# Convolution and Fourier phase of an eight-core hybrid network: image read channels first, normalisation folded into the mixed convolution kernels, PSUM halves divided by role

**Profile.** How to read it: one execution, slowest core, us unless ns; L and a number is a source line. 1 busy time by engine, 2 the same in 40 slices (tenths; PEclk the granted TensorE clock), 3 DMA queues, 4 the chain that set the end, 5 groups by cost and what they waited for, 6 DMA issues and landing times. The chain is left out here.

```text
span 2096.6 us, 41212 instructions; the slowest of 8 cores (2082.0 to 2096.6 us)
## 1 busy us (share of the span) xinstructions
PE 1849.9 (88%) x17512; PEld 1080.9 (52%) x17512; DVE 1290.9 (62%) x2477; ACT 1140.2 (54%) x1422; POOL 588.6 (28%) x462
## 2 busy tenths in 40 slices
PE   4899999999999966999999999996838998469998
PEld 2566666566666542343333333332412454469996
DVE  3677877877877754777777777773138672432332
ACT  2455555555555534777887887885311556252332
POOL 2033443333343242434444444442031101200000
PEclk9899999999999987999999999998755999568999
DMA  3000011100011000000000000000042321300002
GB/s 91 16 22 22 22 26 28 29 24 22 22 27 27 11 21 27 21 26 11 16 16 11 16 16 11 16 11 4 0 87 42 57 48 22 84 3 2 2 2 45
DMA packets 113646, 52.72 MB, mean 25 GB/s; under 512 B 103288, under 2 KB 105848, under 8 KB 112424
## 3 DMA queue, kind: packets, MB, share of 16 engines
q1 hardware_dynamic: 113460, 50.05, 10.5%
HBM read 34.20 MB, written 15.83 MB: 24 GB/s over the span
## 5 line engine op out<-in xcount | busy, mean ns | idle before, releaser
L1200 ACT ACTIVATE b_e<-b_scores,b_k 128x1024 f32<-128x1024 f32 x256 | 270.7, 1108 | 153.0 <-PE b_scores L1124 151.7
L1124 PE MATMUL b_scores<-b_qa,b_ka 64*128 64x512 f32 x1024 | 256.2, 619 | 2.3 <-DVE b_k L1266 2.3
L1209 ACT ACTIVATE b_e<-b_e 128x2048 f32<-128x2048 f32 x128 | 244.7, 1911 | 10.9 <-issue 0.7
L1131 PE MATMUL b_attn<-b_e,b_xn 128*64 128x512 f32 x1024 | 247.9, 605 | 1.5 <-ACT b_e L1209 1.5
L2598 DVE COPY g_filt<-g_made 128x512 f32<-128x512 f32 x64 | 67.0, 1048 | 152.2 <-PE g_made L2554 152.2
L997 POOL TENSOR_TENSOR b_st<-b_st,b_minus_half 128x8 f32<-128x8 f32 x64 | 105.0, 1641 | 179.5 <-DVE b_st L1234 179.5
L1131 PEld LDWEIGHTS b_attn<-b_e,b_xn 128*64 128x64 f32 x1024 | 62.1, 136 | 172.0 <-issue 128.7
L1124 PEld LDWEIGHTS b_scores<-b_qa,b_ka 64*128 64x128 f32 x1024 | 88.6, 187 | 110.1 <-issue 101.1
L2598 ACT COPY g_filt<-g_made 128x512 f32<-128x512 f32 x64 | 66.9, 1046 | 140.6 <-PE g_made L2554 140.6
L2554 PE MATMUL g_made<-w_psi,w_mats 128*128 128x128 f32 x1024 | 135.1, 288 | 0.0
L331 PE MATMUL a_ps<-a_image,a_big 128*64 128x512 f32 (+1 forms) x512 | 127.9, 617 | 6.2 <-DVE a_big L730 6.1
(11 more groups left out here) (340 smaller groups left out, 3913.0 us busy)
## 6 DMA issues: line engine op xcount, KB each, us to landing
a_xn<-x_dram SPq DMA_DIRECT2D x256, 32.0 KB
x_scratch<-a_x SPq DMA_DIRECT2D x32, 256.0 KB, 2.9
b_x2in<-x_scratch SPq DMA_DIRECT2D x32, 256.0 KB, 2.6
bounce_scratch<-c_parts SPq DMA_DIRECT2D x8, 384.0 KB, 4.2
c_qs<-bounce_scratch SPq DMA_DIRECT2D x24, 128.0 KB, 5.2
f_m_in<-stu_m_dram SPq DMA_DIRECT2D x4, 560.0 KB
c_ks<-bounce_scratch SPq DMA_DIRECT2D x4, 384.0 KB, 8.2
a_mix_w<-mix_w_dram SPq DMA_DIRECT2D x1, 1024.0 KB, 8.3
```

What stands on the lines that cost most here:

```text
L1124: t = pe.matmul(scores[:, kb % 2, h * HT:(h + 1) * HT], ka[rows, m % 2, kb * P:(kb + 1) * P], qa[rows, m % 2, :], start=True, stop=True)
L1131: t = pe.matmul(attn[h * C:(h + 1) * C, m % 2, :], xn[:, m % 3, token_block(kb), :], e2[:, kb % 4, h * HT:(h + 1) * HT], start=(kb == 0), ...
L1200: act.activation(e1[:, kb % 4], scores[:, kb % 2], ACT.Exp, bias=k2[:, m % 2, kb * 32:kb * 32 + 1]).then_inc(S["e1"], 1)
L1209: act.activation(e2[:, pair], e1[:, pair], ACT.Exp).then_inc(S["e2"], 2)
```

**Starting point.**

- time, median of 3 runs: 2101.85 us (2091.97 to 2191.09)
- profiled execution: 2098.34 us; span 2096.6 us on the slowest core, 2082.0 to 2096.6 us over the cores
- busy in the span: PE 1849.9 us (88%), DVE 1290.9 (62%), ACT 1140.2 (54%), POOL 588.6 (28%)
- 100 to 200 us: PE busy 94.17 us, DVE 78.23, ACT 56.59, POOL 31.79, granted clock 1.00
- 400 to 500 us: PE busy 94.60 us, DVE 74.58, ACT 50.86, POOL 38.16, granted clock 1.00
- 0 to 40 us: PE busy 14.71 us, DMA busy share 0.42, 112 GB/s

**Task.**

```python
def _gn(v, G=32, eps=1e-5):                 # groups of 2 channels, over all pixels
    m, s = mean(v, group), var(v, group)
    return (v - m) / sqrt(s + eps)

def _L0_conv_ref(x, ...):
    pool = mean(x, axis=(1, 2))
    attention = softmax(relu(pool @ reduction_kernel) @ attention_kernel / 30, axis=-1)
    w_mixed = einsum('bk,khwio->bhwio', attention, conv_kernels)     # 4 kernels, 3 x 3
    y = conv3x3_same(x, w_mixed) + (attention @ bias)[:, None, None, :]
    return relu(batch_norm(y))

def _L1_conv_ref(x, w1, w2, ...):
    xy = irfft(pad(einsum('bixy,ioy->boxy', rfft(x, width)[..., :16], w1)))
    xx = irfft(pad(einsum('bixy,iox->boxy', rfft(x, height)[..., :16, :], w2)))
    h1 = relu((xx + xy) @ ff_w0 + ff_b0)                             # 64 -> 256
    return layer_norm(h1 @ ff_w1 + ff_b1) * ln_g + ln_b              # 256 -> 64

x = x + _L0_conv_ref(_gn(x), ...)
x = x + _L1_conv_ref(_gn(x), ...)
...
```

**Patch.** The host now gives x in three layouts: channels first (`xc`), channels first with a border (`xp`), and pixels first (`x`, now contiguous per partition). Two copies of the raw padded image are loaded straight to the image tile; the transposes of x, the writing of images from PSUM and the copy moved by one column are gone. The normalisation's scale is multiplied into the mixed kernels, its shift goes through the sum of taps into the bias, and the border is filled with the group's mean. Statistics come from the channels-first tile, with two small matmuls for the means of channel pairs. The third row of the kernel becomes half-row matmuls, the lower rows for one sample and the upper for the other. `ps0` is the Fourier and feed-forward's, `ps1` the convolution's. The two inverse transforms are added in PSUM, so that `xt` holds the two halves of the pixels on the two halves of the partitions, and the first feed-forward product runs on 64 rows for each half. The centring of the layer norm goes into the weights `w1` and bias, the last matmul becomes a transpose, and ScalarE evicts it. Kernels are mixed two pairs ahead, `x1` has three pairs of slots.

```diff
...
         ln_b = sb("ln_b", [P, C])
         minus_half = sb("minus_half", [P, NT])
 
-
-        xn = sb("xn", [P, G, NT, 2, C])
-        image = sb("image", [P, G, 34, 34])
-        image_x = sb("image_x", [P, G, 34, 33])
+        xr = sb("xr", [P, G, NT, C])
+        xs = sb("xs", [P, 2, T])
+        image = sb("image", [P, G, PAD, PAD])
+        mixed_w = sb("mixed_w", [P, 2, 3 * COLUMNS])
 
...
             def load(q, e):
-                for s in range(2):
-                    rows = d["x"][q * 2 + s].rearrange("(jj j yp) x c -> jj yp j x c", jj=4, yp=2)
-                    for n in range(NT):
-                        sp.dma_start(xn[:, 2 * e + s, n, 0, :], rows[n // 2, n % 2]).then_inc(x_loaded[2 * e + s], 16)
+                sp.dma_start(xs[:, e, :], d["xc"][q * 2:q * 2 + 2].rearrange("s c t -> (s c) t")).then_inc(xs_loaded[e], 16)
+                for s in range(2):
+                    slot = 2 * e + s
+                    flat = image[:, slot].rearrange("p y x -> p (y x)")
+                    for half in range(2):
+                        sp.dma_start(flat[half * C:(half + 1) * C], d["xp"][q * 2 + s][:, half * PAD:half * PAD + PAD * PAD])\
+                            .then_inc(image_loaded[slot], 16)
+                for s in range(2):
+                    sp.dma_start(xr[:, 2 * e + s], d["x"][q * 2 + s].rearrange("p (n c) -> p n c", c=C)).then_inc(x_loaded[2 * e + s], 16)
 
...
+            def group_means(q, e):
+
+                pe.wait_ge(S["grouped"], q + 1)
+                pe.matmul(ps1[:, 0, 512:516], pair_mean.ap(), group[:, e, 0:4], start=True, stop=True)
+                pe.matmul(ps1[:, 0, 516:518], pair_diff.ap(), group[:, e, 0:4:2], start=True, stop=True).then_inc(S["group_mm"], 1)
 
...
             def attention(q, e):
 
-                pe.wait_ge(S["pooled"], q + 1)
-                for s in range(2):
-                    pe.wait_ge(S["img_act"], q * 2 + (s + 1))
-                    pe.wait_ge(S["img_dve"], q * 2 + (s + 1))
-
-                    pe.matmul(ps0[:, s, 512:512 + KERNELS], st[0:C, 2 * e + s, 0, 23:24].broadcast_to([C, P]), red.ap(),
-                              start=True, stop=True).then_inc(S["att_mm"], 1)
+                pe.wait_ge(S["norm1"], q + 1)
+                for s in range(2):
+                    pe.matmul(ps1[:, 0, s * KERNELS:(s + 1) * KERNELS], st[0:C, 2 * e + s, 0, 23:24].broadcast_to([C, P]), red.ap(),
+                              start=True, stop=True)
+                for k in range(KERNELS):
+                    for half in range(2):
+                        m = pe.matmul(ps1[half * C:(half + 1) * C, 1, 2 * k:2 * k + 2], tap_sum[:, k, :], st[:, 2 * e:2 * e + 2, 0, 22],
+                                      start=True, stop=True)
+                m.then_inc(S["att_mm"], 1)
 
...
             def convolution(q, e, s):
 
-                pe.wait_ge(S["w_ready"], q * 2 + (s + 1))
-                pe.wait_ge(S["img_x"], q * 2 + (s + 1))
-                for t in range(TAP_GROUPS):
-                    rows = slice(0, C) if t == 4 else slice(0, P)
+                pe.wait_ge(S["w_ready"], q * 3 + (s + 1))
+                pe.wait_ge(S["border"], q * 2 + (s + 1))
+                for t in range(3):
                     for yp in range(2):
-
-                        if t < 3:
-                            src = image[rows, 2 * e + s, yp:yp + SIDE:2, t:t + SIDE]
-                        elif t == 3:
-                            src = image_x[rows, 2 * e + s, yp + 1:yp + 1 + SIDE:2, 0:SIDE]
-                        else:
-                            src = image[rows, 2 * e + s, yp + 2:yp + 1 + SIDE:2, 2:2 + SIDE]
-                        m = pe.matmul(ps0[yp * C:(yp + 1) * C, s, 0:512], big[rows, 2 * e + s, t * C:(t + 1) * C],
-                                      src, start=(t == 0), stop=(t == TAP_GROUPS - 1))
+                        pe.matmul(ps1[yp * C:(yp + 1) * C, s, 0:512], mixed_w[:, e, s * COLUMNS + t * C:s * COLUMNS + (t + 1) * C],
+                                  image[:, 2 * e + s, yp:yp + SIDE:2, t:t + SIDE], start=(t == 0), stop=False)
+
+            def last_row(q, e):
+
+                pe.wait_ge(S["w_ready"], q * 3 + 3)
+                for t in range(3):
+                    for yp in range(2):
+                        for s in range(2):
+                            rows, first = slice(s * C, (s + 1) * C), yp + 2 - s
+                            m = pe.matmul(ps1[yp * C:(yp + 1) * C, s, 0:512], mixed_w[rows, e, 2 * COLUMNS + t * C:2 * COLUMNS + (t + 1) * C],
+                                          image[rows, 2 * e + s, first:first + SIDE - 1:2, t:t + SIDE], start=False, stop=(t == 2))
                 m.then_inc(S["conv"], 1)
 
...
-                                          start=True, stop=True)
+                            n = half * (NT // 2) + i
+                            pe.matmul(ps0[half * C:(half + 1) * C, s, i * P:(i + 1) * P], ft[:, slot, 0, n * C:(n + 1) * C], inv_w.ap(),
+                                      start=(i == 0), stop=False, skip_group_check=True)
+                    for g in range(NT):
+                        for half in range(2):
+                            out = ps0[half * C:(half + 1) * C, s, 0:512].rearrange("p (q g x) -> p g q x", g=8, x=4)
+                            m = pe.matmul(out[:, g], ft[:, slot, 1, g * C:(g + 1) * C], inv_h[:, half * C:(half + 1) * C],
+                                          start=False, stop=(g == NT - 1), skip_group_check=True)
                     m.then_inc(S["inv"], 1)
 
...
             def hidden(q, e, hh):
 
                 for s in range(2):
-                    for engine in ("act", "dve"):
-                        pe.wait_ge(S[f"ht_{engine}" if hh == 0 else f"h_{engine}0"], q * 2 + (s + 1))
+                    if hh == 0:
+                        pe.wait_ge(S["ht_dve" if s else "ht_act"], q + 1)
+                    else:
+                        for engine in ("act", "dve"):
+                            pe.wait_ge(S[f"h_{engine}0"], q * 2 + (s + 1))
                     for half in range(2):
-                        m = pe.matmul(ps1[:, s, half * 512:(half + 1) * 512], w0[:, hh * P:(hh + 1) * P],
-                                      xt[:, 2 * e + s, half * 512:(half + 1) * 512], start=True, stop=True)
+                        rows = slice(half * C, (half + 1) * C)
+                        m = pe.matmul(ps0[:, s, half * 512:(half + 1) * 512], w0[rows, hh * P:(hh + 1) * P],
+                                      xt[rows, 2 * e + s, 0:512], start=True, stop=True)
...
                         pe.wait_ge(S[f"h_{engine}1"], q * 2 + (s + 1))
                     for hh in range(2):
                         for half in range(2):
-                            m = pe.matmul(ps1[half * C:(half + 1) * C, s, 0:512], w1[:, hh, :],
+                            m = pe.matmul(ps0[half * C:(half + 1) * C, s, 512:1024], w1[:, hh, :],
                                           big[:, 2 * e + s, hh * T + half * 512:hh * T + (half + 1) * 512],
                                           start=(hh == 0), stop=(hh == 1))
...
@@ -439,79 +431,87 @@
                 for s in range(2):
                     pe.wait_ge(S["ff_b"], q * 2 + (s + 1))
                     for cb in range(4):
-                        m = pe.matmul(ps1[:, s, 512 + cb * P:512 + (cb + 1) * P], ft[:, 2 * e + s, 0, cb * P:(cb + 1) * P], centring.ap(),
-                                      start=True, stop=True)
+                        m = pe.transpose(ps1[:, s, 512 + cb * P:512 + (cb + 1) * P], ft[:, 2 * e + s, 0, cb * P:(cb + 1) * P], ident.ap())
                     m.then_inc(S["ff_t"], 1)
 
...
-            def step(q, e, more):
-                width_spectra(q, e, more)
-                height_spectra(q, e)
+            def step(q, e):
+                more, start = q + 1 < PAIRS, q + 2 < PAIRS
+                width_spectra(q, e)
+                height_transposes(q, e)
+                pe.wait_ge(S["x1_stats"], q * 4 + 4)
                 if q:
                     out_transposes(q - 1, 1 - e)
+                height_spectra(q, e)
+                if more:
+                    convolution(q + 1, 1 - e, 0)
                 mixing(q, 0)
-                if q:
-
-                    pe.wait_ge(S["centred"], q * 2)
                 mixing(q, 1)
                 if more:
-                    convolution(q + 1, 1 - e, 0)
+                    convolution(q + 1, 1 - e, 1)
                 spectra_transposes(q, e)
+                if start:
+                    if q:
+                        pe.wait_ge(S["centred"], q * 2)
+                    group_means(q + 2, e)
                 if more:
-                    convolution(q + 1, 1 - e, 1)
+                    last_row(q + 1, 1 - e)
                 inverse(q, e)
                 if more:
+                    if start:
+                        pe.wait_ge(S["var1"], q + 3)
+                    elif q:
+                        pe.wait_ge(S["centred"], q * 2)
```

(222 more changed lines are left out.)

358 lines of the change are left out of this document (162 added, 196 removed).

**Outcome.** Change in run time: -6.2%.

| | before | after |
|---|---|---|
| time, median | 2101.85 us (2091.97 to 2191.09) | 1963.17 us (1962.04 to 1979.88) |
| span of the profiled execution, slowest core | 2096.6 us | 1960.2 us |
| one step of the pipeline (mean of 10 and 11 steps) | 45.20 us | 36.38 us |
| transposes of `x1` for pair 0 begin | 56.40 us | 53.75 us |
| first load of the next phase | 786.4 us | 652.0 us |

The ratio of the mean times is 0.938 (95% interval 0.929 to 0.947); it and the times of the experiments leave out the executions in which the four cores of a die, half of the chip, ran longer at a lower granted clock. The time lies under the 2030 us that were forecast, and under the range that began at 1985 us. The whole difference was made in the phase that the diff touches: its successor begins 134.4 us earlier, and the span is 136.4 us shorter.

The account below looks back on a forecast made before the run. TensorE was taken as the limit of the first 740 us. Saving 6.4 us a step less 1.3 given back, fifteen steps at 5.1 us make 77 us; with the prologue's 7 us, 2100 - 70 = 2030 us, range 1985 to 2090.

Parts of the forecast that it names:

- TensorE as the limit: First 740 us: TensorE, busy 94% at a full granted clock, was taken to set the 45.2 us step.
- Row halves side by side: Half-row matmuls on TensorE: the two row halves overlap, -6.4 us a step; without it +0.3 us; overlap taken as likelier.
- TensorE's work saved: Pipeline step: sum of TensorE's terms, -6.4 us a step with overlap of row halves.
- The centring: Layer norm's centring product on TensorE: half of it leaves, since a transpose is one instruction, 1.0 us a step.
- the transposes of x: TensorE, each step: the transposes of x leave, 1.91 us.
- the feed-forward product: First feed-forward product, 7.2 us a step on TensorE: would take half if row halves overlap.
- the small matmuls: New small matmuls on TensorE: an estimated cost of 0.6 us a step.
- the convolution: Convolution on TensorE: 9.4 us becomes 5.6 us of full instructions plus 6.5 us of half-row ones, or half that with overlap.
- the waits: TensorE's waits for normalised spectra and feed-forward evictions: expected to grow, so 1.3 us a step was given back.
- kernel mixing in one block: VectorE, before the next pair's statistics: mixing (three products 3.71 us) in one block lengthens the wait for the spectra.
- The prologue: Before the first step: about twice the bytes are loaded, perhaps 7 us later.
- The way to the other side: Row halves run one after another, TensorE saves nothing, and the kernel-mixing block and longer prologue make it 2115 us.

**Why the prediction was right about the direction and too cautious about the size.**

The kernel went from a median of 2101.85 to one of 1963.17 us (ratio of the means 0.938) because a step of the 16-step pipeline, which TensorE limits, fell from 45.20 to 36.38 us. Of the 8.8 us, 6.3 come from matmuls on the two row halves of the array (64 rows each) running at the same time: with these kept apart everywhere, in the last row of the convolution and in the first feed-forward product, the step took 42.70 us and the kernel 2056 us. The remaining 2.5 us are other work taken from TensorE, and waits that are gone.

- **TensorE as the limit: right.** With the first feed-forward product put back on full rows the step took 39.76 us, +3.38, against 3.22 us by which TensorE's own time for it had shrunk: what this product costs TensorE, it costs the step.
- **Row halves side by side: right, and it was the condition of the forecast.** Eight instructions of the feed-forward product take 1.99 us instead of 3.60. The 24 half-row instructions of the convolution take 2.85 us, and twice that when a full-array matmul stands between the two samples' halves. The Trainium skill, page "TensorEngine Tiling (Array Packing)", section "Key Properties", says that different tiles can do weight loads and matmuls in parallel; the trace agrees, with 0.12 us an instruction for four tiles (2.85 over 24) and 0.24 for two (2.84 over 12). A half-row instruction is thus not cheap by itself: alone on its row half it costs the 0.24 us of one on all 128 rows (12 in 2.82 us before). For the feed-forward product the overlap is inferred from this; no run queued its two halves apart.
- **TensorE's work saved: 6.4 us a step forecast, 6.7 measured** (the 8.8 less 2.06 us of waits). The centring was sized right (1.02 us against 1.0). The rest agrees partly by luck: the transposes of x gave 1.74 us instead of 1.91 and the feed-forward product 3.22 instead of 3.6, and the small matmuls cost 0.94 us more instead of the estimated 0.6; against that the convolution gave 1.12 us instead of 0.5, and 0.58 us of small differences elsewhere were not forecast.
- **The term that was mis-sized: the waits.** The prediction gave 1.3 us a step back, a figure for which it named no row, because it thought that kernel mixing in one block would lengthen the wait for the normalised spectra and that the feed-forward would wait for its evictions. Instead the waits fell by 2.06 us, from 2.69 to 0.63: an error of 3.4 us, 50 us over fifteen steps, most of the gap between 2030 and 1963 us. Two things were missed.
  - The order of the work. The convolution of the first sample now stands between the height spectra and the mixing, 2.7 us of work for TensorE just where it had waited 1.52 us. With that convolution alone put back behind the mixing TensorE waited 2.48 us there, and a step took 38.95 us, or 40.50 where the granted clock fell as well. Before the change the two waits for the spectra had been 2.00 us together, so the spectra did come later against TensorE's work, as forecast, by about 0.5 us (its cause was not tried), and the convolution hid it. From the code, and not tried: before the change this place was barred, since the convolution wrote to the part of `ps0` that held the width spectra until ScalarE had read them; `ps1` gives it room of its own.
  - The length of the block of kernel mixing. It was read off a row in which three products took 3.71 us, 1.24 each. Nine products of the new kind (192 columns instead of 320) take 3.80 us, 0.42 each; what this is worth of the 3.4 us was not tried. In the kernel before, three of the same 320-column products took 1.71 us some microseconds earlier, in a stretch where GpSimd was idle, and 3.71 us in one where it worked. Here are the two for VectorE, and then GpSimd's next work, in the timelines of the kernel before:

```profile
298.72 1.71 DVE L730 SCALAR_TENSOR_TENSOR a_big<-a_conv_w,a_sm,a_big 128x320 f32<-128x320 f32 x3
303.67 3.71 DVE L730 SCALAR_TENSOR_TENSOR a_big<-a_conv_w,a_sm,a_big 128x320 f32<-128x320 f32 x3
```

```profile
301.31 1.64 POOL L257 TENSOR_TENSOR a_ln<-a_ln,a_minus_half 128x8 f32<-128x8 f32 x1 [7.74 <-DVE a_ln L808]
303.02 1.04 POOL L260 TENSOR_TENSOR a_ft<-a_ft,a_ln 128x512 f32<-128x512 f32 x1
304.14 1.39 POOL L260 TENSOR_TENSOR a_ft<-a_ft,a_ln_g 128x512 f32<-128x512 f32 x1
```

  And the block in the kernel after, with GpSimd idle until 318.23 us:

```profile
309.25 3.80 DVE L713 SCALAR_TENSOR_TENSOR a_mixed_w<-a_conv_w,a_sm,a_mixed_w 128x192 f32<-128x192 f32 x9
...
318.23 0.70 POOL L244 TENSOR_TENSOR a_st<-a_st,a_minus_half 128x2 f32<-128x2 f32 x1 [14.12 <-DVE a_st L754]
```

  The Trainium skill, "GPSIMD Engine Reference", section "Specifications", says that GpSimd shares its SBUF interfaces with VectorE and that VectorE instructions with two SBUF inputs contend for them; these products read two SBUF tensors, and the rows agree (a third of a row is 0.57 us alone and 1.24 beside GpSimd). On the eight cores of the kernel before, the 417 of these products that ran with GpSimd idle took at most 0.55 us, and the 336 that ran for half their time or more beside its 128x512 products had a median of 1.44; in the kernel after all 1152 ran with GpSimd idle, at 0.42 at most. That the contention is the cause was read off these coincidences; no run moved GpSimd's work alone.
- **The prologue: wrong in sign, small.** 7 us later were forecast for twice the bytes, without a row for the size; the first step began 2.65 us earlier (53.75 against 56.40 us). The bytes did rise: 230 GB/s in the first 20 us and 178 in the next 20 are 8.2 MB, where the kernel before had moved 112 GB/s in the first 40 us, 4.5 MB, and the first convolution did begin later, at 39.87 us instead of 30.30. What the forecast missed stands behind it: from the end of that convolution to the first step the kernel before took 14.1 us, with the transposes of the next pair and waits of 1.49, 5.67 and 1.09 us for VectorE, the kernel after 2.9 us; the next pair's transposes are gone, and its statistics come ahead of the convolution. Whether the higher rate comes from the new layout was not tried.
- **The way to the other side: wrong.** Without the overlap of row halves the kernel was expected to end at 2115 us, from +0.3 us a step of TensorE's work (+0.4, added up again from the prediction's terms) and the longer waits. It took 2056 us (ratio 0.980, 0.973 to 0.987), since most of the waits had gone and a step was still 2.5 us shorter.
- **The eviction that moved to ScalarE** was not a term of the forecast. Put back on VectorE alone, it made TensorE wait 0.67 us for the height spectra and the step 0.89 us longer.

**What to carry to other kernels.**

Where TensorE limits an fp32 pipeline and the contraction has 64 rows, as here, lay two independent operands on the two row halves and alternate between them in the queue: here that was worth 6.3 of 45 us a step. Before giving back a gain to waits, walk the new order of the queue once and see what work now stands in the old gap; 2.7 us of convolution moved into a wait of 1.5 us removed it. A duration taken from a row holds for what ran beside it: look at the same instruction elsewhere in the trace before it is multiplied.

**What the hardware showed that was not expected.**

- **Program order alone does not part the row halves.** With all half-row matmuls of one sample queued ahead of the other's, 24 instructions took 3.78 us, between the 2.85 us of alternation and the 5.5 us (two times 2.77) of a full-array matmul in between. The weight loads, two per 0.44 us at the ends and four to six in the middle, show both halves at work for a part of the time.
- **A wait can cost more than its length.** With the convolution behind the mixing, TensorE stood idle for 2.48 us once in a step, and in most steps the granted clock then fell to 0.50, the 1.2 GHz level, so that the next 64 small matmuls took 3.62 us instead of 2.08: a step of 40.50 us where the wait alone made 38.95. The length of the wait does not decide alone. In the kernel before, with a wait of 1.52 us at the same place, the granted clock stayed at 1.00 from 100 to 720 us; with the convolution's last row split by a full-array matmul, a wait of 1.0 us in each step, beside two of 0.3, was followed by a fall to 0.50 in 45 of 104 cases on the eight cores, and the step then took up to 41.49 us instead of 40.23. What decides is open here.
- **A tiny VectorE instruction can last as long as GpSimd's.** In that same kernel with the last row split, a VectorE product of 128x2 elements with both inputs in SBUF began 0.2 us after a 128x512 product of GpSimd and ended 0.02 us after it, in 104 of 104 cases: 1.05 to 1.07 us, where it takes 0.15 us in the kernel after. VectorE's evictions come 0.9 us later by it, and TensorE's wait of 1.0 us follows.
